# Two of layer 1's four exact fp32 blocks taken as three rounded passes

### Which function is being tuned?

```python
B, F, D = (512, 32, 32)
def _cin_forward(inputs, filters):
    x0 = inputs
    prev = inputs
    outs = []
    for W in filters:                               # 32*32 -> 128 maps, then 32*128 -> 128 maps
        z = jnp.einsum('bhd,bmd->bhmd', x0, prev)
        b, h, m, d = z.shape
        z = z.reshape(b, h * m, d)
        cur = jnp.einsum('bpd,pn->bnd', z, W[0])
        cur = jax.nn.relu(cur)
        prev = cur
        outs.append(cur)
    result = jnp.concatenate(outs, axis=1)
    return jnp.sum(result, axis=-1)
...
e = jnp.stack([tbl_0[ids[:, 0]], tbl_1[ids[:, 1]], ...], axis=1)      # 1024 x 32 x 32, fp32
z = _cin_forward(e, (filter_0, filter_1))
h = jnp.concatenate([z, dense_ctx], axis=1)
h = jnp.maximum(h @ W_top1 + b_top1, 0.0)
h = jnp.maximum(h @ W_top2 + b_top2, 0.0)
y = h @ W_top3
```

### What does the change do?

Blocks 2 and 3 of the next group's products are no longer contracted as exact fp32. ScalarE rounds them to fp32r in two halves, in a row behind step 3 (`round_pairs`), ahead of the last block's rounding. VectorE's subtraction behind step 3 now makes the remainders of blocks 2, 3 and the last in one instruction (128x1536 in place of 128x512). TensorE contracts blocks 0 and 1 exactly behind step 4; behind step 5 it makes two fp32r matmuls of each rounded block (with the filter's low and high part) and one of its remainder with the filter's high part; the last block stays behind step 6. The copy of the next group's fields moves from behind step 3 to behind step 4. The filter of blocks 2 and 3 is split once at the start. Group 0 keeps its exact blocks. `pooled0` now lies in place in `pooled0_wide`.

```diff
-PAIRS_AFTER, CONTRACT_AFTER = [0, 2], [4, 4, 5, 5, 6]
+PAIRS_AFTER = [0, 2]
+
+ROUNDED = 2
+FULL_AFTER, HIGH_AFTER, RESTS_AFTER, LAST_CONTRACT_AFTER = 4, 5, 5, 6
 REPEAT_AFTER = [0, 2]
-LAST_COPIES, LAST_AFTER = 3, 3
+LAST_COPIES, ROUND_AFTER, REST_AFTER = 3, 3, 3
...
-FIELDS_AFTER, MAPS_AFTER, SPLIT_AFTER, POOL_MAPS_AFTER, POOL_TOTAL_DURING = 3, 6, 6, 7, 5
+FIELDS_AFTER, MAPS_AFTER, SPLIT_AFTER, POOL_MAPS_AFTER, POOL_TOTAL_DURING = 4, 6, 6, 7, 5
...
+        rounded = sb("rounded", [P, BLOCKS - ROUNDED, COLS], fp32r)
+        rests = sb("rests", [P, BLOCKS - ROUNDED, COLS], fp32r)
+        last_high, last_pairs = rounded[:, FULL - ROUNDED, :], rests[:, FULL - ROUNDED, :]
+        filter0_high = sb("filter0_high", [P, FULL - ROUNDED, MAPS], fp32r)
+        filter0_low = sb("filter0_low", [P, FULL - ROUNDED, MAPS], fp32r)
...
+            act.wait_ge(filter0_ready, 1)
+            nc.scalar.activation(filter0_high[:, :, :], filter0_sum[:, ROUNDED:FULL, :],
+                                 ACT.Copy).then_inc(filter0_rounded, 1)
...
+            def round_pairs(G, par, half):
+
+                act.wait_ge(pairs_ready, (G - 1) * 2 + BLOCKS + half + 1)
+                if half == 0:
+                    act.wait_ge(block_contracted, G * BLOCKS)
+                cols = slice(half * HALF, (half + 1) * HALF)
+                nc.scalar.activation(rounded[:, 0:FULL - ROUNDED, cols], pairs[:, par, ROUNDED:FULL, cols],
+                                     ACT.Copy).then_inc(pairs_rounded, 1)
...
-                    if more1 and step == LAST_AFTER:
+                    if more1 and step == ROUND_AFTER:
+                        round_pairs(G + 1, 1 - par, 0)
+                        round_pairs(G + 1, 1 - par, 1)
                         take_last(G + 1, 1 - par)
...
+            dve.wait_ge(filter0_rounded, 1)
+            nc.vector.tensor_tensor(filter0_low[:, :, :], filter0_sum[:, ROUNDED:FULL, :],
+                                    filter0_high[:, :, :].bitcast(fp32), ALU.subtract).then_inc(filter0_split, 1)
...
-            def last_low(G, par):
+            def take_rests(G, par, first):
+                if first < FULL:
+                    dve.wait_ge(pairs_rounded, G * 2)
                 dve.wait_ge(last_high_ready, G + 1)
-                nc.vector.tensor_tensor(last_pairs[:, :], pairs[:, par, FULL, :], last_high[:, :].bitcast(fp32),
-                                        ALU.subtract).then_inc(last_ready, 1)
+                nc.vector.tensor_tensor(rests[:, first - ROUNDED:, :], pairs[:, par, first:, :],
+                                        rounded[:, first - ROUNDED:, :].bitcast(fp32),
+                                        ALU.subtract).then_inc(rests_ready, 1)
...
+            def contract_rounded(G, high):
+
+                for t in range(ROUNDED, FULL):
+                    at = t - ROUNDED
+                    if high:
...
+                        pe.wait_ge(pairs_rounded, G * 2)
+                        nc.tensor.matmul(maps_sum[:, :], filter0_low[:, at, :], rounded[:, at, :], start=(t == 0), stop=False)
+                        nc.tensor.matmul(maps_sum[:, :], filter0_high[:, at, :], rounded[:, at, :], start=False, stop=False)
+                    else:
+                        pe.wait_ge(rests_ready, G + 1)
+                        nc.tensor.matmul(maps_sum[:, :], filter0_high[:, at, :], rests[:, at, :], start=False,
+                                         stop=False).then_inc(block_contracted, 1)
...
-                    for t in range(BLOCKS):
-                        if more1 and step == CONTRACT_AFTER[t]:
+                    if more1 and step == FULL_AFTER:
+                        for t in range(ROUNDED):
                             contract(G + 1, 1 - par, t)
+                    if more1 and step == HIGH_AFTER:
+                        contract_rounded(G + 1, True)
+                    if more1 and step == RESTS_AFTER:
+                        contract_rounded(G + 1, False)
+                    if more1 and step == LAST_CONTRACT_AFTER:
+                        contract(G + 1, 1 - par, FULL)
```

More of the change, by code:

```diff
@@ L125, in dlrm_tower @@
         pairs = sb("pairs", [P, 2, BLOCKS, COLS])
-        last_pairs = sb("last_pairs", [P, COLS], fp32r)
-        last_high = sb("last_high", [P, COLS], fp32r)
+        rounded = sb("rounded", [P, BLOCKS - ROUNDED, COLS], fp32r)
[3 more added lines that the diff above has]
+        filter0_low = sb("filter0_low", [P, FULL - ROUNDED, MAPS], fp32r)
         last_mask = sb("last_mask", [P, 2])
@@ L134, in dlrm_tower @@
         maps_low = sb("maps_low", [P, 2, COLS], fp32r)
-        pooled0 = sb("pooled0", [P, BATCH])
         scaled = sb("scaled", [P, 2, 2, S_FILLS * COLS])
@@ L139, in dlrm_tower @@
         pooled0_wide = sb("pooled0_wide", [P, BATCH_TILES * COLS])
+        pooled0 = pooled0_wide[:, :].rearrange("p (t c) -> p t c", t=BATCH_TILES)[:, :, 0:P]
         pooled1 = filter1_full[:, 0:BATCH]
@@ L200, in dlrm_tower @@
         masks_ready = sem("masks_ready")
-        last_ready = sem("last_ready")
+        pairs_rounded = sem("pairs_rounded")
+        rests_ready = sem("rests_ready")
+        filter0_rounded = sem("filter0_rounded")
+        filter0_split = sem("filter0_split")
         last_filter_high = sem("last_filter_high")
@@ L388, in fold_pooled @@
                 pool.wait_ge(pooled_folded, 2 * bt + 1)
-                nc.gpsimd.tensor_tensor(pooled0[:, bt * P:(bt + 1) * P], wide[:, 0:P], wide[:, P:2 * P],
+                nc.gpsimd.tensor_tensor(pooled0[:, bt, :], wide[:, 0:P], wide[:, P:2 * P],
                                         ALU.add).then_inc(pooled_folded, 1)
@@ L469, in take_last @@
                     act.wait_ge(block_contracted, G * BLOCKS)
-                nc.scalar.activation(last_high[:, :], pairs[:, par, FULL, :], ACT.Copy,
+                nc.scalar.activation(last_high, pairs[:, par, FULL, :], ACT.Copy,
                                      scale=last_mask[:, 1:2]).then_inc(last_high_ready, 1)
@@ L679, in group @@
                             make_pairs(G + 1, 1 - par, half)
-                    if more1 and step == LAST_AFTER:
-                        last_low(G + 1, 1 - par)
+                    if more1 and step == REST_AFTER:
+                        take_rests(G + 1, 1 - par, ROUNDED)
                     if more1 and step == SPLIT_AFTER:
@@ L695, in _ @@
                 first_pairs(t)
-            last_low(0, 0)
+            take_rests(0, 0, FULL)
             split_maps(0, 0)
@@ L739, in contract @@
                 if t == FULL:
-                    pe.wait_ge(last_ready, G + 1)
-                    nc.tensor.matmul(maps_sum[:, :], last_filter[:, :], last_pairs[:, :], start=False,
+                    pe.wait_ge(rests_ready, G + 1)
+                    nc.tensor.matmul(maps_sum[:, :], last_filter[:, :], last_pairs, start=False,
                                      stop=True).then_inc(block_contracted, 1)
@@ L747, in contract @@
                                  stop=False).then_inc(block_contracted, 1)
+            def contract_rounded(G, high):
+                for t in range(ROUNDED, FULL):
+                    at = t - ROUNDED
+                    if high:
+                        if t == 0:
+                            pe.wait_ge(maps_low_ready, G)
+                            pe.wait_ge(pooled0_added, G + 1)
+                            pe.wait_ge(turned_copied, turned_before(G))
+                        pe.wait_ge(pairs_rounded, G * 2)
+                        nc.tensor.matmul(maps_sum[:, :], filter0_low[:, at, :], rounded[:, at, :], start=(t == 0), stop=False)
+                        nc.tensor.matmul(maps_sum[:, :], filter0_high[:, at, :], rounded[:, at, :], start=False, stop=False)
+                    else:
+                        pe.wait_ge(rests_ready, G + 1)
+                        nc.tensor.matmul(maps_sum[:, :], filter0_high[:, at, :], rests[:, at, :], start=False,
+                                         stop=False).then_inc(block_contracted, 1)
             def turn_half(half):
@@ L834, in _ @@
             pe.wait_ge(last_filter_ready, 1)
+            pe.wait_ge(filter0_split, 1)
             for t in range(BLOCKS):
@@ L852, in pooled0_term @@
                 nc.tensor.matmul(top_bank(n)[:, :], top1[:, 0, o * P:(o + 1) * P],
-                                 pooled0[:, half * 512:(half + 1) * 512], start=True, stop=False)
+                                 pooled0[:, half * TILES:(half + 1) * TILES, :], start=True, stop=False)
             def pooled1_term(n, half, o):
```

### What does the profiler show before the change?

One profiled execution on the slowest core, in us unless ns is written; L12 is line 12 of the kernel. 1 busy time (PEld: TensorE's weight loads), 2 busy tenths in 40 slices (PEclk: granted clock), 3 DMA queues, 4 the chain that ended last, 5 costly groups with the idle time before them and its releaser, 6 DMA issues.

```text
span 1768.3 us, 34526 instructions
## 1 busy us (share of the span) xinstructions
PE 1717.1 (97%) x6911; PEld 1286.7 (73%) x6911; DVE 1493.7 (84%) x4779; ACT 1297.6 (73%) x4579; POOL 1431.4 (81%) x791
## 2 busy tenths in 40 slices
PE   0899999999999999999999999999999999999999
PEld 0577777777777777777777777777777777777774
DVE  2688898898888888889888888888888988888883
ACT  2477787777777778778777777777877777777774
POOL 7488888888888888888888888888888886776764
PEclk9999999999999999999999999999999999999999
DMA  4212211221221221222122122122122212212200
GB/s 101 84 47 76 79 59 62 79 73 48 80 80 44 77 79 49 72 79 65 56 80 77 44 80 79 44 77 79 52 68 80 65 55 77 77 40 76 77 1 0
DMA packets 87282, 115.79 MB, mean 65 GB/s; under 512 B 15752, under 2 KB 37576, under 8 KB 87257
## 3 DMA queue, kind: packets, MB, share of 16 engines
q1 hardware_dynamic: 78777, 110.80, 19.7%
q0 software_dynamic: 8192, 4.21, 1.4%
q10 hardware_dynamic: 288, 0.52, 0.1%
HBM read 107.22 MB, written 8.26 MB: 65 GB/s over the span
## 4 chain that ended last, share of the span: by engine, by line
PE 97%; SPq 2%; DMA 0%; DVE 0%; issue 0%; ACT 0%
PE inner L801 27%; PE inner L803 27%; PE inner L802 27%; PE maps_sum L746 12%; SPq L241 1%; PE maps_sum L741 1%; PE inner L864 1%; PE inner L783 1%; PE inner L857 0%; PE inner L852 0%; PE maps_sum L730 0%; SPq L246 0%; DMA dense_in<-in_dense_ctx 0%; SPq L255 0%; PE inner L793 0%
## 5 line engine op out<-in xcount | busy, mean ns | idle before, releaser
L498 ACT ACTIVATE scaled<-inner,fields 128x128 f32<-128x128 f32 x4096 | 1113.9, 383 | 350.1 <-PE inner L803 326.5
L670 DVE SCALAR_TENSOR_TENSOR scaled<-inner,fields,scaled 128x128 f32<-128x128 f32 x4096 | 1131.5, 342 | 195.4 <-PE inner L803 144.2
L373 POOL TENSOR_TENSOR scaled<-scaled 128x2048 f32<-128x2048 f32 (+2 forms) x384 | 1081.6, 2817 | 233.0 <-DVE scaled L670 207.1
L801 PE MATMUL inner<-filter_high,maps_low 128*128 128x512 f32 x2048 | 864.6, 422 | 1.4 <-DVE maps_low L623 1.4
L803 PE MATMUL inner<-filter_high,maps_high 128*128 128x512 f32 x2048 | 808.4, 395 | 0.0
L802 PE MATMUL inner<-filter_low,maps_high 128*128 128x512 f32 x2048 | 807.1, 394 | 0.0
L801 PEld LDWEIGHTS inner<-filter_high,maps_low 128*128 128x128 f32 x2048 | 385.7, 188 | 126.7 <-issue 25.5
L802 PEld LDWEIGHTS inner<-filter_low,maps_high 128*128 128x128 f32 x2048 | 386.4, 189 | 109.4 <-issue 30.1
L803 PEld LDWEIGHTS inner<-filter_high,maps_high 128*128 128x128 f32 x2048 | 385.4, 188 | 90.5
L359 POOL DMA_INDIRECT embedded<-in_tbl,ids_all x256 | 244.6, 956 | 69.7 <-issue 48.5
L746 PE MATMUL maps_sum<-pairs,filter_sum 128*128 128x512 f32 x512 | 240.4, 592 | 0.0
(11 more groups left out here) (75 smaller groups left out, 309.2 us busy)
## 6 DMA issues: line engine op xcount, KB each, us to landing
pairs<-wrapped_fields SPq DMA_DIRECT2D x313, 256.0 KB, 4.4
repeated<-wrapped_fields SPq DMA_DIRECT2D x63, 256.0 KB, 2.9
wrapped_fields<-early_t SPq DMA_DIRECT2D x126, 64.0 KB
embedded<-in_tbl,ids_all POOLq DMA_INDIRECT x256
top<-in_W_top SPq DMA_DIRECT2D x2, 256.0 KB, 2.9
top<-in_W_top SPq DMA_DIRECT2D x1, 512.0 KB, 4.5
pairs<-wrapped_fields ACTq DMA_DIRECT2D x2, 256.0 KB, 4.9
ids_all<-in_ids SPq DMA_DIRECT2D x1, 112.0 KB, 2.3
```

Source lines behind the costliest of these rows:

```text
L373: nc.gpsimd.tensor_tensor(tiles[:, :, 0:width], tiles[:, :, 0:width], tiles[:, :, width:2 * width], ALU.add).then_inc(folded, 1)
L498: last = nc.scalar.activation(scaled[:, duo, a, at:at + MAPS], s_banks[a][:, c * MAPS:(c + 1) * MAPS], ACT.Copy, scale=fields[:, par, j, i ...
L670: nc.vector.scalar_tensor_tensor(out=acc, in0=v_banks[step % 2 * 2 + a][:, c * MAPS:(c + 1) * MAPS], scalar=fields[:, par, duo * 2 + a, h: ...
L801: nc.tensor.matmul(y[:, :], low, filter1_high[:, cols], start=True, stop=False)
```

### What were the times without the change?

| | |
|---|---|
| median of 3 runs | 1769.7 us (1769.18 to 1769.96) |
| profiled execution, its own time | 1770.05 us |
| its span | 1768.3 us |
| TensorE (PE) busy | 1717.1 us, 97% |
| VectorE (DVE) busy | 1493.7 us, 84% |
| ScalarE (ACT) busy | 1297.6 us, 73% |
| GpSimd (POOL) busy | 1431.4 us, 81% |
| chain that ended last | PE 97%, SP queue 2% |
| in that chain: three lines of the fills, L801 to L803 | 27% each |
| in that chain: exact blocks, L746 | 12% |
| in that chain: last block, L741 | 1% |
| product of one half on DVE, L614, 128x1280 | 1481 ns, x126 |
| longest wait of PE (dense input, at the start) | 45.0 us, once; its other three waits 0.8 to 1.7 us |

### Did it help?

The edit saved 1.1% of the run time.

The changed kernel takes 1750.39 us (median of 4 runs, 1749.91 to 1750.70), the kernel before beside it 1769.83 us (1769.18 to 1770.09). The ratio is 0.9891, with a 95% interval of 0.9875 to 0.9906. The difference is 19.4 us, or 0.31 us in each of the 63 groups that the change touches.

A forecast was written before the change was run, and what follows sets the result against it. The prediction took TensorE to bound the kernel: six fp32r matmuls for two exact blocks save 0.31 us in each of 63 groups, about 20 us, giving 1750 us, range 1746 to 1758.

The forecast's parts named there:

- TensorE bounds the kernel, so what it streams less comes off the time: Whole kernel: TensorE is 97% of the closing chain; streaming less saves time if no other engine makes it wait.
- An exact block costs 0.86 us and three rounded passes 0.70 us: TensorE, blocks 2 and 3: exact pair 1.71 us, six fp32r matmuls about 1.40 us, 0.31 us less per group.
- ScalarE's two further roundings fit behind step 3: ScalarE: two roundings, about 0.7 us each, the first largely in a 0.50 us wait; TensorE needs the bank later.
- VectorE's longer subtraction is absorbed: VectorE behind step 3: subtraction grows from 0.68 to 1.75 us, delays step 4's chain 0.8 us; two banks ahead absorb it.
- The later fields' copy and the split of the filter cost nothing: Fields' copy leaves its place on ScalarE; filter split at the start costs well under a microsecond, beside a 45.0 us wait.
- The forecast's way to a slower kernel: ScalarE's three roundings slip past its banks, stalling TensorE a microsecond per group, 0.7 us net: about 1812 us; chance slower 0.04.

### Why was the prediction right?

The prediction was 1750 us (1746 to 1758), and the kernel took 1750.39 us. The main cause is in TensorE's stream: two exact fp32 blocks of 1.71 us became six fp32r matmuls of 1.39 us in 63 groups, 63 x 0.32 = 20.2 us, of which 19.4 us were measured. In the profiled executions the span fell by 19.5 us, although the wait for the dense input at the start was 0.6 us longer (45.6 against 45.0 us), so 20.1 us went behind it. With only the exact matmuls put back, and all the new work left on ScalarE and VectorE, the kernel took 1769.26 us, the time of before (1769.41 us beside it).

**TensorE bounds the kernel, so what it streams less comes off the time.** Right. It was 97% of the closing chain (the work that ended last, followed back) before and after, and its matmuls show no wait inside the groups in either trace. Leaving out two more matmuls per group, 63 x 2 x 0.2325 = 29.3 us by their start-to-start distance, gave 1719.94 us when VectorE's subtraction was kept short as well; that is 30.4 us under the changed kernel. The 1.1 us beyond the sum stay open.

**An exact block costs 0.86 us and three rounded passes 0.70 us.** Right in size. The distance between starts was the figure to use: a record of one fp32r matmul lasts 0.39 to 0.40 us while they start every 0.23 us, so a sum of durations would have charged 6 x 0.39 = 2.3 us for the six, and as much for the two exact blocks (four records of 0.59 us): no gain at all. Their weight loads, records of 0.19 us, hide in that distance. The Trainium skill, "FP8 and Floating Point Precision", section "TensorE Precision Notes", says that a true FP32 matmul makes four passes through the array. The trace agrees nearly: 0.855 us of an exact block is 3.7 of the distances of 0.2325 us. A quarter of an exact block is 0.214 us, and an fp32r matmul takes 0.019 us more than that, so three in place of one exact block save 19% here and not 25%.

**ScalarE's two further roundings fit behind step 3.** Right, and for the reason given. They were put at 0.7 us each and took 0.69 and 0.63 us. The wait for the products' second half fell only from 0.50 to 0.33 us, though the first rounding was to fit largely into it: most of its room came from the fields' copy of 0.49 us, which had stood there and moved a step later. From the start of step 3's scaling to the start of step 4's, 3.63 us became 4.18 us: a delay of 0.55 us, where 0.68 us was forecast. TensorE met it only after the two exact blocks, 1.71 us later than it would have without them. Moving those blocks behind step 5, with all work the same, gave 1817.5 us, with TensorE's weight loads waiting for ScalarE's scaling 126 times. The forecast's way to a slower kernel, a stall of a microsecond per group and 1812 us (its own terms, 1769.7 + 63 x 0.7, give 1814 us), is thus real; the order of the contractions is what keeps it away. The share of the two added roundings in that stall was not measured alone.

**VectorE's longer subtraction is absorbed.** Right for the change. It was estimated at 1.75 us and took 1.74 us; VectorE's chain of step 4 began 3.73 us after that of step 3, where it had been 3.02 us, so 0.71 us later where 0.8 us was forecast, and VectorE still waited for TensorE after it. What the forecast did not consider is the engine that the subtraction reaches without a semaphore: GpSimd, of which the last section tells. In the changed kernel no cost of it was found: ScalarE waits nowhere for GpSimd, and TensorE's weight loads wait 0.6 us in all for ScalarE inside the groups. When TensorE's stream was cut by two more matmuls per group, the kernel took 1724.73 us with the long subtraction and 1719.94 us with the short one, though in the latter two matmuls of another kind were left out. The trace with the long one shows ScalarE waiting 7.7 us for GpSimd and TensorE's weight loads 3.9 us for ScalarE, the trace with the short one neither.

**The later fields' copy and the split of the filter cost nothing.** Right together: they are part of the work that the run with the exact matmuls put back kept, at the time of before. Neither was tried alone.

### What carries over to other kernels?

Where one engine is the whole chain, price its instructions by the distance between their starts, and then check for every other engine how late its buffers may come free: an engine with 22% idle time (ScalarE here) can still stall the bound one if its work falls in a row before a bank is wanted, and a stretch of the bound engine's other work placed right behind that row takes the wait away (here 67 us by the place of two matmuls). After a gain, look for the next engine in line before cutting further, also for effects that no semaphore shows.

### What did the runs show of the hardware?

VectorE's subtraction of two SBUF operands held up GpSimd almost until it ended. GpSimd's 128x2048 fold by form (busy us, mean ns, idle before it), before the change and after it:

```profile
L373 POOL TENSOR_TENSOR scaled<-scaled 128x2048 f32<-128x2048 f32 x128 | 608.7, 4755 | 212.9 <-DVE scaled L670 207.1 <-ACT scaled L498 5.8
L384 POOL TENSOR_TENSOR scaled<-scaled 128x2048 f32<-128x2048 f32 x128 | 675.5, 5277 | 124.0 <-DVE scaled L701 121.2 <-ACT scaled L521 2.5
```

The subtraction took 0.68 us before and 1.74 us after; in a run with it back at 0.68 us the fold took 4767 ns. Over 128 folds the difference is 128 x 0.52 = 67 us, as much as the subtraction itself grew: 63 x (1.745 - 0.678) = 67 us. In the changed kernel the 61 folds that overlap the subtraction took 5.99 us on average and the other 67 took 4.63 us. The timeline there, with three folds in a row that meet no subtraction and three of which the first does:

```profile
896.00 8.49 POOL L384 TENSOR_TENSOR scaled<-scaled 128x2048 f32<-128x2048 f32 x3
907.26 1.74 DVE L648 TENSOR_TENSOR rests<-pairs,rounded 128x1536 fp32r<-128x1536 f32 x1
907.78 9.57 POOL L384 TENSOR_TENSOR scaled<-scaled 128x2048 f32<-128x2048 f32 x3
```

The Trainium skill, "SBUF — State Buffer", section "Who interferes with whom", says that a VectorE instruction with two SBUF inputs contends with a GpSimd instruction that reads SBUF; the folds agree.

The Trainium skill, "SBUF — State Buffer", section "SBUF: two separate sides", also says that of the two the one that starts first gets the ports for its whole instruction and the other blocks. The folds agree with that as far as they go: wherever one overlaps the subtraction, the subtraction had begun at least 0.2 us earlier. For the other order there are GpSimd's indirect gathers. In a run of the changed kernel without the two matmuls of the filter's low part, one gather began 0.07 us before the subtraction and another 0.10 us before it (timeline of GpSimd and VectorE):

```profile
284.07 2.63 POOL L370 DMA_INDIRECT embedded<-in_tbl,ids_all  x1 [0.30 <-issue]
284.14 1.75 DVE L648 TENSOR_TENSOR rests<-pairs,rounded 128x1536 fp32r<-128x1536 f32 x1
690.58 0.94 POOL L370 DMA_INDIRECT embedded<-in_tbl,ids_all  x1 [0.30 <-issue]
690.68 1.75 DVE L648 TENSOR_TENSOR rests<-pairs,rounded 128x1536 fp32r<-128x1536 f32 x1
```

The first gather took 2.63 us where the mean was 0.96 us in the kernel before, about the length of the subtraction more; the second took 0.94 us. In the kernel before, a gather that began beside the subtraction of 0.68 us took 1.53 us:

```profile
1256.08 1.53 POOL L359 DMA_INDIRECT embedded<-in_tbl,ids_all  x1 [0.30 <-issue]
1256.11 0.68 DVE L618 TENSOR_TENSOR last_pairs<-pairs,last_high 128x512 fp32r<-128x512 f32 x1
```

The traces of the two kernels and of the four trial runs have 40 gathers that overlap the subtraction, and all of them divide in this way. The 14 that began at most 0.07 us before it, or during it, ended 0.82 to 0.84 us after it; the 26 that began 0.10 us or more before it took 0.94 to 0.97 us. So a gather is held until the subtraction ends only if the subtraction begins within the gather's first tenth of a microsecond or has begun already. That fits the rule of the first comer if a gather takes the ports only at that point, which no run shows directly. A gather that came first did not lengthen the subtraction: none of the 63 in the run above took longer than 1.754 us. Recorded spans on GpSimd are rough, and which part of a gather is held up, these runs can't tell.
